# A two-layer graph network on one core: another order of loads, stores and products in the kernel's first part

**Profile.** The page is one execution under the profiler, slowest core; times in us unless marked ns, Lnnn a source line. Parts: engine busy times, 40 slices in busy tenths (PEclk is TensorE's granted clock), DMA queues, the critical chain, the costliest instruction groups (busy, mean ns, idle before and its releaser), DMA issues.

```text
span 4675.1 us, 75179 instructions
## 1 busy us (share of the span) xinstructions
PE 3532.2 (76%) x15915; PEld 2564.9 (55%) x15916; DVE 2409.4 (52%) x7105; ACT 1607.4 (34%) x4212; POOL 3403.5 (73%) x3664
## 2 busy tenths in 40 slices
PE   8999999999999999989999544444443555555653
PEld 6555555555555555557887444444443555555553
DVE  6565555656555565642337322222222766666666
ACT  5545555554555555446667211111110000000000
POOL 1777777777777777776764777777777777777775
PEclk9999999999999999999999555555555877777675
DMA  8544444444444444439993111111112434443445
GB/s 243 146 138 137 140 138 141 138 141 139 136 140 138 141 138 141 139 116 298 293 294 107 59 53 53 52 53 52 53 52 81 128 105 107 107 107 99 105 108 91
DMA packets 460153, 590.18 MB, mean 126 GB/s; under 512 B 65456, under 2 KB 380848, under 8 KB 460080
## 3 DMA queue, kind: packets, MB, share of 16 engines
q0 software_dynamic: 128512, 318.04, 22.4%
q1 hardware_dynamic: 331584, 271.50, 20.3%
HBM read 392.61 MB, written 197.07 MB: 126 GB/s over the span
## 4 chain that ended last, share of the span: by engine, by line
POOL 61%; issue 21%; PE 10%; DVE 3%; POOLq 2%; DMA 2%; ACT 0%; DVEq 0%; SPq 0%; ACTq 0%
POOL s_rows L534 16%; POOL d_rows L574 15%; POOL arena L526 15%; POOL arena L587 15%; PE ps L1064 8%; POOLq L310 1%; PE ps L884 1%; DMA arena<-x_half,idx 1%; DVE arena L1586 1%; POOLq L311 1%; DMA arena<-s_rows 0%; DVE arena L1575 0%; DVE stats L1474 0%; PE ps L995 0%; DVE arena L1471 0%
## 5 line engine op out<-in xcount | busy, mean ns | idle before, releaser
L574 POOL DMA_INDIRECT d_rows<-arena,adr x832 | 804.0, 966 | 299.4 <-issue 251.2
L587 POOL DMA_INDIRECT arena<-x_half,idx x832 | 799.6, 961 | 253.5 <-issue 245.6
L526 POOL DMA_INDIRECT arena<-y_rows,idx x784 | 756.2, 965 | 305.7 <-issue 238.3
L534 POOL DMA_INDIRECT s_rows<-arena,adr x784 | 771.3, 984 | 254.5 <-issue 253.3
L1120 PE MATMUL ps<-agg,arena 128*128 x1664 | 415.3, 428 | 488.6 <-ACT arena L781 482.9
L995 PE MATMUL ps<-f3s,arena 128*128 128x256 f32 x3136 | 729.2, 386 | 31.6 <-ACT ps L669 26.3
L1172 PE MATMUL ps<-arena 128*128 128x128 f32 x1664 | 340.5, 368 | 493.7 <-DMA arena<-x_half,idx 464.2
L984 PE MATMUL ps<-arena,f2s 128*128 128x512 f32 x1568 | 705.1, 592 | 0.0
L995 PEld LDWEIGHTS ps<-f3s,arena 128*128 128x128 f32 x3136 | 581.6, 190 | 174.5 <-ACT ps L669 95.4
L1383 DVE TENSOR_TENSOR arena<-arena,ps 128x512 f32<-128x512 f32 x392 | 270.1, 689 | 779.1 <-PE ps L995 779.1
L1120 PEld LDWEIGHTS ps<-agg,arena 128*128 128x128 f32 x1664 | 357.1, 317 | 540.6 <-issue 540.6
(11 more groups left out here) (219 smaller groups left out, 5270.0 us busy)
## 6 DMA issues: line engine op xcount, KB each, us to landing
arena<-s_rows SPq DMA_DIRECT2D x104, 1048.0 KB, 5.7
arena<-d_rows SPq DMA_DIRECT2D x52, 1040.0 KB
arena<-de_rows SPq DMA_DIRECT2D x392, 128.0 KB, 3.6
d_rows<-arena,adr POOLq DMA_INDIRECT x832, 2.3
arena<-x_half,idx POOLq DMA_INDIRECT x832
s_rows<-tpl_s SPq DMA_DIRECT2D x98, 131.0 KB, 3.4
arena<-y_rows,idx POOLq DMA_INDIRECT x784
s_rows<-arena,adr POOLq DMA_INDIRECT x784, 2.5
```

The lines of the kernel that those rows point to most:

```text
L526: pool.indirect_dma_start(gath[b][:, t, :], None, y_rows, bass.IndirectOffsetOnAxis(ap=idx[b][:, t:t + 1], axis=0)).then_inc(gathered[b], 16)
L534: pool.indirect_dma_start(s_rows, bass.IndirectOffsetOnAxis(ap=adr[b][:, t:t + 1], axis=0), msg[b][:, t, :], None).then_inc(scattered[b], 16)
L574: pool.indirect_dma_start(d_rows, bass.IndirectOffsetOnAxis(ap=adr2[b][:, t:t + 1], axis=0), drow[b][:, t, :], None).then_inc(scattered_d[ ...
L587: pool.indirect_dma_start(gath2[b][:, t, :], None, x1_half, bass.IndirectOffsetOnAxis(ap=idx2[b][:, t:t + 1], axis=0)).then_inc(gathered2[ ...
```

**Timings so far.**

| what | us |
|---|---|
| median of 3 runs (4679.93 to 4692.58) | 4685.57 |
| span of the profiled execution | 4675.1 |
| busy: PE, POOL, DVE, ACT | 3532.2, 3403.5, 2409.4, 1607.4 |

**Computes.**

```python
# x: 6250 nodes x 256;  src, dst, edge_weight: 100000 edges, sorted by dst
# layer 0 (row = src, col = dst, d = edge_weight)
env = 0.5 * (cos(d * pi / 10) + 1) * (d < 10)
rbf = exp(-0.5 * ((d[:, None] - centers) / (abs(widths) + 1e-5)) ** 2)      # 64 per edge
r = silu((rbf * env[:, None]) @ rbf_w1 + rbf_b1) @ rbf_w2 + rbf_b2
W = silu(silu(r @ filt_w1 + filt_b1) @ filt_w2 + filt_b2) @ filt_w3 + filt_b3
msg = (x[col] @ node_w + node_b) * W
agg = segment_sum(msg, row, N)
out = layernorm(x + agg) * ln_g + ln_b
x = layernorm(x + out * sigmoid(out @ gate_w + gate_b))
# layer 1: mean of weighted neighbours, first half of x forth, second half back
x_fwd = segment_sum(w * x[col, :128], row, N) / clip(deg_row, 1)
x_bwd = segment_sum(w * x[row, 128:], col, N) / clip(deg_col, 1)
x = layernorm(x + concat([x_fwd, x_bwd]))
```

**Patch.** The bias row is loaded once, ahead of x, and broadcast when it is read; `src` has a semaphore of its own and lands before x's second chunk. The sync engine's list is sorted anew: stores of y, loads of distances and blank tiles alternate. ScalarE calculates the first two squares and tanhs ahead of y's last chunk, and a one-column Silu stands behind the Sin. TensorE's list has the histograms and totals at other places between y's products, and the first layer of group 0 ahead of the openings of the banks. VectorE makes group 0's radial basis before group 1's one-hots.

```diff
@@ sync
             sp.dma_start(nws[:, :, :], ...).then_inc(first_in, 16)
+            sp.dma_start(node_b, rows[0:1, H:2 * H].to_broadcast([P, H])).then_inc(bias_row, 16)
             sp.dma_start(xt_c[0], xT_v[0]).then_inc(xt_in[0], 16)
-            sp.dma_start(node_b[:, 0:H], ...).then_inc(bias_rows, 16)
-            sp.dma_start(node_b[:, H:2 * H], ...).then_inc(bias_rows, 16)
-            for t, d in ((key[0], src), (key[1], dst), (wt, wgt)):
+            sp.dma_start(key[0], src).then_inc(src_in, 16)
+            sp.dma_start(xt_c[1], xT_v[1]).then_inc(xt_in[1], 16)
+            for t, d in ((key[1], dst), (wt, wgt)):
                 sp.dma_start(t, d).then_inc(edges_in, 16)
-            sp.dma_start(xt_c[1], xT_v[1]).then_inc(xt_in[1], 16)
...
-            for c in range(4):
+            for c in range(3):
                 y_step(c)
...
             blank_ends(0, 8)
             sp.wait_ge(envelope, 3)
             sp.dma_start(de_rows[1, :]..., ea).then_inc(env_out, 16)
-            y_step(4)
-            blank_ends(8, 20)
-            y_step(5)
+            y_step(3)
+            blank_ends(8, 12)
             sp.wait_ge(env_out, 32)
             sp.wait_ge(hist_mm, 2)
-            for g in range(2):
-                load_de(g, 0, g)
-            blank_ends(20, 28)
+            load_de(0, 0, 0)
+            load_de(1, 0, 1)
+            y_step(4)
+            blank_ends(12, 20)
+            y_step(5)
+            load_de(2, 0, 2)
+            blank_ends(20, 24)
             y_step(6)
-            for g in range(2, 4):
-                load_de(g, 0, g)
-            blank_ends(28, 36)
-            for g in range(4, 6):
-                load_de(g, 1, g % 4)
-            blank_ends(36, NB)
-            for g in range(6, 8):
-                load_de(g, 1, g % 4)
+            load_de(3, 0, 3)
+            blank_ends(24, 32)
+            load_de(4, 1, 0)
+            blank_ends(32, 40)
+            load_de(5, 1, 1)
+            blank_ends(40, NB)
+            load_de(6, 1, 2)
+            load_de(7, 1, 3)
@@ scalar
             for c in range(CHUNKS):
+                if c == CHUNKS - 1:
+                    act.wait_ge(weights_in, 16 * n_weights)
+                    act.wait_ge(params_set, 2)
+                    act.wait_ge(hist_mm, 2)
+                    radial(0, 0, 0)
+                    radial(1, 0, 1)
                 y_evacuate(c, c % 2)
                 if c == 2:
                     act.wait_ge(envelope, 1)
                     A(eb, ea, ACT.Sin).then_inc(envelope, 1)
+                    A(warm[:, :], ones[:, 0:1], ACT.Silu)
...
             for g in range(4):
                 stage_idx(g, 0, g)
-            radial(0, 0, 0)
-            radial(1, 0, 1)
@@ tensor
             y_product(0)
-            y_product(1, 0, 4)
+            y_product(1)
             histogram(0)
-            y_product(1, 4, CB)
+            y_product(2, 0, 4)
             totals(0)
+            y_product(2, 4, CB)
             fused()
-            y_product(2)
-            y_product(3, 0, 4)
+            y_product(3)
             histogram(1)
             starts_of(0)
-            y_product(3, 4, CB)
+            y_product(4, 0, 4)
             totals(1)
-            y_product(4, 0, 4)
+            y_product(4, 4, CB)
             tables(0)
-            y_product(4, 4, CB)
...
+            pe.wait_ge(y_evac, 4 * CHUNKS - 3)
+            layer1(0, 0)
             pe.wait_ge(bases_set, 1)
...
             rank_step(0, 0)
-            layer1(0, 0)
             pe.wait_ge(s1_done, 1)
             layer1(1, 1)
+            pe.wait_ge(y_evac, 4 * CHUNKS)
             layer23(0, 0)
@@ vector
-            dve.wait_ge(edges_in, 48)
+            dve.wait_ge(src_in, 16)
...
             spreads(0)
+            dve.wait_ge(edges_in, 32)
             digits(1)
...
             for g in range(2):
                 one_hot_rank(g, g)
-            for g in range(2):
                 radial_basis(g, g)
```

More of the change, by code:

```diff
@@ L89, in build @@
         negc = sb("negc", [P, 1])
+        warm = sb("warm", [P, 1])
         zscale = sb("zscale", [P, 1])
@@ L215, in build @@
         xt_c = [early(CB * H).rearrange("p (k n) -> p k n", k=2) for _ in range(4)]
-        node_b = early(2 * H)
+        node_b = early(H)
         wr, ea, eb = early(EC), early(EC), early(EC)
@@ L237, in build @@
         ps = ctx.enter_context(nc.psum_tensor("ps", [P, 8, 512], f32))
-        row_in, edges_in, first_in, weights_in = (
-            sem("row_in"), sem("edges_in"), sem("first_in"), sem("weights_in"))
+        row_in, src_in, edges_in, first_in, weights_in = (
+            sem("row_in"), sem("src_in"), sem("edges_in"), sem("first_in"), sem("weights_in"))
         default_set = sem("default_set")
@@ L254, in build @@
         xt_in = [sem(f"xt_in{b}") for b in range(4)]
-        y_open, y_biased, bias_rows = sem("y_open"), sem("y_biased"), sem("bias_rows")
+        y_open, y_biased, bias_row = sem("y_open"), sem("y_biased"), sem("bias_row")
         y_out = [sem(f"y_out{b}") for b in range(2)]
@@ L357, in _ @@
             sp.dma_start(nws[:, :, :], node_w.rearrange("(k p) n -> p k n", p=P)).then_inc(first_in, 16)
+            sp.dma_start(node_b, rows[0:1, H:2 * H].to_broadcast([P, H])).then_inc(bias_row, 16)
             sp.dma_start(xt_c[0], xT_v[0]).then_inc(xt_in[0], 16)
-            sp.dma_start(node_b[:, 0:H], rows[0:1, H:2 * H].to_broadcast([P, H])).then_inc(bias_rows, 16)
-            sp.dma_start(node_b[:, H:2 * H], rows[0:1, H:2 * H].to_broadcast([P, H])).then_inc(bias_rows, 16)
-            for t, d in ((key[0], src), (key[1], dst), (wt, wgt)):
+            sp.dma_start(key[0], src).then_inc(src_in, 16)
+            sp.dma_start(xt_c[1], xT_v[1]).then_inc(xt_in[1], 16)
+            for t, d in ((key[1], dst), (wt, wgt)):
                 sp.dma_start(t, d).then_inc(edges_in, 16)
-            sp.dma_start(xt_c[1], xT_v[1]).then_inc(xt_in[1], 16)
             sp.dma_start(wr, wrow[0, :].rearrange("(p n) -> p n", p=P)).then_inc(row_in, 16)
@@ L512, in _ @@
                    allow_small_or_imprecise_dtypes=True).then_inc(consts, 1)
-            pool.wait_ge(edges_in, 48)
+            pool.wait_ge(edges_in, 32)
             G.tensor_copy(natrec[:, :, 1], key[1]).then_inc(kept, 1)
@@ L603, in y_bias @@
                 w = 2 if j < 3 else 1
-                A(ps[:, j, 0:w * H], node_b[:, 0:w * H], ACT.Copy).then_inc(y_biased, 1)
+                A(ps[:, j, 0:w * H].rearrange("p (a b) -> p a b", a=w), node_b[:, None, :].to_broadcast([P, w, H]),
+                  ACT.Copy).then_inc(y_biased, 1)
             def y_evacuate(c, b):
@@ L615, in y_evacuate @@
                         y_bias(c + 1, j)
-            act.wait_ge(bias_rows, 32)
+            act.wait_ge(bias_row, 16)
             for j in range(4):
                 y_bias(0, j)
[L620 to L624, removed]
             def radial(g, q, b):
@@ L685, in act_group @@
                     stage_rec(g + 1, q + (b + 1) // 4, (b + 1) % 4)
-            act.wait_ge(weights_in, 16 * n_weights)
-            act.wait_ge(params_set, 2)
-            act.wait_ge(hist_mm, 2)
+            for c in range(CHUNKS):
+                if c == CHUNKS - 1:
[4 more added lines that the diff above has]
+                    radial(1, 0, 1)
+                y_evacuate(c, c % 2)
+                if c == 2:
+                    act.wait_ge(envelope, 1)
+                    A(eb, ea, ACT.Sin).then_inc(envelope, 1)
+                    A(warm[:, :], ones[:, 0:1], ACT.Silu)
             act.wait_ge(kept, 4)
@@ L958, in rank_step @@
                    skip_group_check=True).then_inc(rank_mm, 1)
[L960 to L963, removed]
             def layer1(g, b):
@@ L1008, in pe_group @@
                     layer5(g - 1, b + 1)
+            pe.wait_ge(y_evac, 4 * CHUNKS - 3)
+            layer1(0, 0)
+            pe.wait_ge(bases_set, 1)
+            mm(ps[:, 7, 0:GT * NB2], ident[:, :],
+               offs[:, :, :].rearrange("p a b -> p (a b)")[:, None, :].to_broadcast([P, GT, NB2]),
+               start=True, stop=False, skip_group_check=True)
             pe.wait_ge(table_set, 2)
```

**After the run.** Run time stayed within half a per cent, down by 0.14%.

The changed kernel takes 4679.7 us (median of 15 runs, 4674.75 to 4685.99), the kernel before 4685.92 us (15 runs): 6.2 us less, a ratio of 0.9986 with a 95% interval of 0.998 to 0.9993. That is half of the 12 us that were forecast, and inside the forecast range. The profiled execution has a span of 4677.9 us; the two spans (4675.1 before) are single executions and say nothing on the difference, so the traces are read for moments within the first stage, and the medians for the time. Each trace is one execution: two kernels of this case whose programs are the same up to GpSimd's eighth gather differ by 0.60 us in the issue of y's last store, so at and behind that store a difference of under 1 us between two traces isn't read as an effect.

The account below looks back on a forecast made before the run. GpSimd's indirect DMAs bound the first stage, whose start two waits set; the first scatter 12 us earlier, passed on one for one, takes 4685.6 to 4673.5 us. Range 4661 to 4684.

Parts of the forecast that it names:

- From then on nothing moves GpSimd's list but itself: GpSimd's indirect DMAs, 822 in 1050 us at 1.28 us each: the change brings what the first scatter moves, one for one.
- The first gather 11 to 15 us earlier, near 69 us: GpSimd's first gather, at 82.47 us behind y's last store, was to come 11 to 15 us earlier, near 69 us.
- 2 us at the start: TensorE's first products waited 4.43 us for the bias; 2 us of gain were taken there.
- 3 to 5 us at the histogram: TensorE was idle 3.12 us before the histogram; 3 to 5 us of gain were taken there.
- 6.5 us at the store: y's last chunk left PSUM at 70.08 us, its store was issued at 76.60; 6.5 us of gain taken there.
- From first gather to first scatter it was 36.1 us; I take 36 to 38 again: On GpSimd, the span from gather to scatter stays 36 to 38 us, so the scatter starts near 106, 12 us earlier.
- some 12 were forecast: The sync engine's blank tiles were to begin some 12 us earlier, where the DMA share was 0.63.
- this collision: In the DMA queues, the gathers come earlier too and collide with the blank stores as before.
- The way to a slower kernel: ScalarE's two tanhs wait for distances behind blank tiles; last y store 7 us later, about 4692 us; slower 0.06.

**Why the prediction came out half right.**

The forecast was 4673.5 us, 12 us faster; measured were 4679.7 us, 6.2 us faster. The main cause of the outcome: the loads in their new order (bias and source nodes ahead) and TensorE's order of products close a wait ahead of the first histogram and bring y and the tables of tiles earlier, so that the blank tiles (49 stores that fill each block's last tile ahead of the scatters), for which GpSimd's first scatter waits, begin at 40.04 us instead of 51.16; this brought the first scatter from 118.59 to 113.50 us. It was no more than that because GpSimd's 16 first gathers, which now also start earlier, hold up the last blank tiles in the DMA engines.

The first half is shown by putting parts back. With the sync engine's store list put back alone the whole gain stayed (4670.79 us against 4677.81 before on the same chip, ratio 0.9985, interval 0.9975 to 0.9994). With the first two tanhs put back alone, behind y's last chunk, it stayed too (4671.55 us, ratio 0.9986). With the loads and the products' order put back, and the list and the tanhs kept, no gain is told from noise (4678.34 us against 4680.29, ratio 0.9999, interval 0.9989 to 1.0008). These intervals overlap, so the moments in the traces bear the split more than the times do: the first scatter came at 110.81 and 112.31 us in the first two, and at 116.17 in the third, where 2.42 of the 5.09 us were left. Whether the loads and products would do as well with list and tanhs both put back wasn't run. The second half is shown by holding eight of the gathers behind the blank tiles: these were landed by 103.98 us instead of 113.50.

Point by point:

- "From then on nothing moves GpSimd's list but itself", so the first scatter moves the end one for one: held. In eight kernels the last scatter of the stage came 1983.1 to 1984.9 us after the first. By the traces the change brought 5.09 us at the first scatter and 4.16 us at the last one; the medians have 6.2 us, with an interval of some 3 to 9 us. The 4 to 5 us of the traces lie within it; where the rest would come from isn't shown.
- The first gather 11 to 15 us earlier, near 69 us: this missed; it came 7.85 us earlier, at 74.62 us. The terms: 2 us at the start were 0.66, because TensorE then waited for x's first chunk instead of the bias (products from 8.97 us instead of 9.63). 3 to 5 us at the histogram were 4.96 (y out of PSUM 5.62 us earlier, less the 0.66; the histogram's wait and its slower run, 3.12 and 2.51 us, were 5.63). 6.5 us at the store were 3.29: the store no longer stood 6.52 us behind the last chunk, but still 3.23, since the new list keeps a load of distances and four blank tiles ahead of it. And the way from the store's issue to the gather grew by 1.06 us (5.87 to 6.93). The sum is 0.66 + 4.96 + 3.29 - 1.06 = 7.85.
- "From first gather to first scatter it was 36.1 us; I take 36 to 38 again", so a scatter near 106 us: this is the step that failed in its mechanism. In the changed kernel the scatter came at 113.50 us, 7.5 us later than that; 5.6 of these came from the gather and only 1.9 from this span, which measured 38.88 us. But the span is no constant. With the last y store issued first, the gather came at 69.38 us, just where the prediction had it, and the scatter still only at 112.93 us, 43.55 us later; the forecast of a scatter near 106 us would have failed even if every term ahead of it had held. The blank tiles did begin 11.1 us earlier (some 12 were forecast), but all 49 have to land, and an earlier gather only puts more of these stores behind gathers: 23 of them had been issued when the first gather began at 69.38 us, 29 when it began at 74.62. The prediction named this collision, and then priced it as if the scatter hung on the gather. That the forecast range held the measured time is in part luck: it was wide enough for a gain of half the size.
- The way to a slower kernel, ScalarE waiting for the distances with its two new tanhs: in the changed kernel there is no such wait. With the old list it does occur (8.41 us), and the first scatter came at 110.81 us all the same, for the same reason: the first scatter hangs on the blank tiles and not on the gather.
- On the page "DMA: Bandwidth & Descriptors" of the Trainium skill, in the section "Issuing engines are not separate DMA queues", it says that DMAs issued by the scalar, sync or gpsimd engine all run on the same 16 DMA engines and interleave. The trace agrees: with 8 gathers less in flight the sync engine's nine last blank stores went out in 10.61 us instead of 18.21.

**What to carry to other kernels.**

When an engine waits for two streams of transfers that share the DMA engines, moving the first one earlier can bring next to nothing while the second ends last (here 0.57 us for 5.24): ask at the later wait what it is for, and count the transfers that are still open when the other stream begins. A span between two events, read once from a trace, is no constant to add to another start. Data that a short idle time of TensorE waits for can be worth more than that wait: 3.12 us of waiting here were followed by a granted clock of 0.50 and cost another 2.51 us in the histogram (5.41 against 2.90 at 1.00).

**What the runs showed of the hardware.**

Gathers of 128 rows of 1 KB cost the DMA engines far more beside a backlog of plain stores than later. From 80 to 96 us the gathers took 80.3% of the engines' time for 0.93 MB, which is 0.93 MB in 12.8 us of all 16 engines, 72 GB/s. In the steady part of the same kernel, from 125 to 2050 us, the DMA view has gathers and scatters together, beside fewer loads and stores, at:

```profile
q0 software_dynamic: 72262, 199.74, 31.8%
q1 hardware_dynamic: 80564, 67.45, 14.4%
```

That is 199.74 MB in 612 us of all engines, 326 GB/s, more than four times as fast. The median time from issue to landing of a gather was 14.0 us in the crowded stretch and 3.1 us in the steady part. The kernel that holds eight of the first gathers until the blank tiles have landed shows the same with gathers alone. It issues these eight at the same pace as before, from 104 to 114 us, where the blank tiles are through and mostly loads are beside them:

```profile
q0 software_dynamic: 281, 0.79, 41.3%
q1 hardware_dynamic: 842, 0.71, 34.9%
...
arena<-y_rows,idx POOLq DMA_INDIRECT x8, 4.5
```

That is 0.79 MB in 4.13 us of all engines, 191 GB/s, and 4.5 us to landing.

The share of busy DMA time therefore isn't a measure of work done: it stood at 0.96 with 273 GB/s from 50 to 75 us and at 0.97 with 138 GB/s from 75 to 100 us, by the windows view of the kernel after:

```profile
50.00:75.00 25.00, 24.57 (x109) 16.47 (x108) 20.33 (x56) 15.04 (x36) 0.38 (x1) 1.00 0.96 273
75.00:100.00 25.00, 16.43 (x53) 9.92 (x52) 7.91 (x23) 8.93 (x24) 15.15 (x16) 0.80 0.97 138
```

The Trainium skill, on the page "DMA: Bandwidth & Descriptors", section "Queues, rings and completion order", has each DMA engine take turns between the queues it has work for, a packet at a time. The trace agrees as far as both queues moved in every 4 us from 80 to 96 us; it counts 337 packets of the gathers against 1329 of the other queue, so as the profile counts packets the turns weren't one for one. Why a gather's packet takes so much longer there was not tried and stays open.
